# Preparation, sampling and the hand-over to the windows: rearranged loads and copies, offsets of three sets in one product

### Which function is being tuned?

```python
q = conv1x1(x, Wq, bq)                       # x is group-normalised, (128, 56*56) for an image
o = gelu(bn(dwconv3x3 three times, stride 2 (q)))      # 64 channels x 2 groups x 49 positions
o = conv1x1(o, off_w).reshape(Bg, 2, NS, NW)           # offsets of NS=784 samples for NW=49 windows
samp = bilinear(x, grid + tanh(o) * 2 / 56)            # (C, NW, NS), offsets of less than a pixel
k, v = conv1x1(samp, Wk, bk), conv1x1(samp, Wv, bv)
attn = softmax(einsum(q_window * SCALE, k) + bias)     # 8 heads, 64 queries x 784 samples for a window
x = x + conv1x1(attn @ v, Wp, bp)
t = t + attention(ln(t)); t = t + experts(ln(t))
```

### Which lines change?

Preparation: the image comes in seven transfers over two queues instead of two; ScalarE, not GpSimd, forms the tap diagonals, and loads two function tables by small activations; the subtractions of the query parts move from GpSimd to VectorE; the mean rows are written in strided groups, after all patches have come, and the store of the query parts moves into the sampling block. Sampling: with TURN = 3, one product gives the offsets of three sets (108 of 128 rows used), and one tanh covers them; the table that selects grows threefold. The bias table comes in four transfers issued by ScalarE within the sampling stage. ScalarE issues the direct copies; the last six sets are stored as three pieces, each contiguous. Products whose results nobody reads are added, five at the end of sampling and eight at the start of the windows. Windows: keys are projected two windows ahead (three before), and ScalarE issues the first window's key stack.

```diff
--- before.py
+++ after.py
...
-FULL = NS // STORE
-LEFT_OVER = NS - FULL * STORE
-OFFSETS = (SETS - 1) * SET + C
-STORES = FULL + 1
+FULL = 4
+ENDS, END_STORE = 3, 2 * SET
+SLACK = FULL * STORE + ENDS * END_STORE - NS
+TURN = C // SET
+TURNS = -(-SETS // TURN)
+OFFSETS = (TURNS - 1) * TURN * SET + C
...
+                for i in range(0, WH, 2):
+                    sp.dma_start(t[:, cols_of(i)], d["x_win"][:, cols_of(i)]).then_inc(x_in[i], DMA)
+                    if i == 0:
+                        sp.dma_start(ident[:], d["identity"]).then_inc(ident_in, DMA)
+                sp.dma_start(gmat[:], d["group_mean"]).then_inc(gmat_in, DMA)
                 front.load(sp, d)
                 front.load_means(sp)
-                sp.wait_ge(third_part, BY_DVE)
-                sp.wait_ge(third_by_dve, WH - BY_DVE)
-                sp.dma_start(d["qw_parts"].rearrange("p c t -> c p t"), parts).then_inc(front.q_stored, DMA)
             @block.gpsimd
...
-                pool.wait_ge(params_in, PARAMS * DMA)
-                pool.wait_ge(consts_in, 2 * DMA)
-                for n in range(3):
-                    shape = [C, TAPS, C]
-                    pool.tensor_tensor(diagonals[:, n], ident[:].unsqueeze(1).to_broadcast(shape),
-                                       taps[:, n].unsqueeze(2).to_broadcast(shape), ALU.mult).then_inc(diag_ok, 1)
-                for i in range(WH):
-                    cols = slice(i * ROWT, (i + 1) * ROWT)
-                    pool.wait_ge(first_part, i + 1)
-                    pool.tensor_tensor(q_win[:, cols], q_win[:, cols], parts[:, 0, cols], ALU.subtract).then_inc(rest_ok, 1)
-                    if 0 < i <= BY_DVE:
-                        third(pool, i - 1, third_part)
...
+                def rest(i):
+                    dve.wait_ge(first_part, i + 1)
+                    dve.tensor_tensor(q_win[:, cols_of(i)], q_win[:, cols_of(i)], parts[:, 0, cols_of(i)], ALU.subtract).then_inc(rest_ok, 1)
+
+                def third(i):
+                    dve.wait_ge(second_part, i + 1)
+                    dve.tensor_tensor(parts[:, 2, cols_of(i)], q_win[:, cols_of(i)], parts[:, 1, cols_of(i)],
+                                      ALU.subtract).then_inc(front.third_part, 1)
...
                 dve.wait_ge(conv_mm, 1)
                 dve.tensor_copy(c1[:, 1 + PE_ROWS:, 1:], conv_ps(RS - PE_ROWS, RS)).then_inc(conv_out, 1)
+                for i in range(EARLY):
+                    rest(i)
                 dve.wait_ge(conv_mm, 2)
                 dve.tensor_copy(c2[:, 1:, 1:], conv_ps(RS // 2, RS // 2)).then_inc(conv_out, 1)
-                for i in range(BY_DVE, WH):
-                    third(dve, i, third_by_dve)
+                for i in range(EARLY, WH):
+                    rest(i)
+                for i in range(WH):
+                    third(i)
...
+                for i in range(1, WH, 2):
+                    act.dma_start(t[:, cols_of(i)], d["x_win"][:, cols_of(i)]).then_inc(x_in[i], DMA)
+                    if i == 1:
+                        act.dma_start(taps[:], d["conv_taps"]).then_inc(taps_in, DMA)
+                act.dma_start(wq[:], d["wq_t"]).then_inc(wq_in, DMA)
+                for dst, src in ((small[:, 0:1], d["bq"]), (small[:, 1:2], d["gamma"]), (small[:, 2:3], d["beta"])):
                     act.dma_start(dst, src).then_inc(params_in, DMA)
-                act.dma_start(kept.bias[:], d["bias_table"]).then_inc(kept.bias_in, DMA)
...
+                act.wait_ge(ones_set, 1)
+                act.activation(func_sets[:, 0:1], ones[:, 0:1], ACT.Sqrt)
+                act.wait_ge(ident_in, DMA)
+                act.wait_ge(taps_in, DMA)
+                for n in range(3):
+                    for tap in range(TAPS):
+                        last = act.activation(diagonals[:, n, tap], ident[:], ACT.Copy, scale=taps[:, n, tap:tap + 1])
+                    last.then_inc(diag_ok, 1)
                 act.wait_ge(dve_done, TO_VAR)
                 act.activation(std[:], var[:], ACT.Sqrt).then_inc(gn_sqrt, 1)
+
+                act.activation(func_sets[:, 1:2], ones[:, 0:1], ACT.Gelu)
                 act.wait_ge(zeroed, 3)
                 act.wait_ge(params_in, PARAMS * DMA)
...
+                def second(i):
+                    act.wait_ge(rest_ok, i + 1)
+                    act.activation(parts[:, 1, cols_of(i)], q_win[:, cols_of(i)], ACT.Copy).then_inc(second_part, 1)
+
+                for i in range(EARLY):
+                    second(i)
                 act.wait_ge(conv_mm, 3)
                 act.wait_ge(features_zeroed, 1)
                 for g in range(GROUPS):
                     rows = slice(GC * g, GC * g + GC)
                     act.activation(front.by_group[rows, g], gps[rows, 0:NW], ACT.Gelu, bias=small[rows, 2:3],
                                    scale=small[rows, 3:4]).then_inc(feat_ready, 1)
+                for i in range(EARLY, WH):
+                    second(i)
...
-        self.select = m.sb("select_sample", [C, SHOTS, C])
-
+        self.select = m.sb("select_sample", [C, TURN, SHOTS, C])
...
-        yield from ((0, slice(32 * r, 32 * r + 3 * SC), slice(0, SHOTS)) for r in range(RS // (SHOTS * SC)))
-        for s in [RS - 1, *range(0, NS, RS)]:
-            q, i = divmod(s, SET)
-            r, k, j = i // (SHOTS * SC), i // SC % SHOTS, i % SC
-            step = SC if s == RS - 1 else 3 * SC
-            first = 32 * r + j + (step if s == 0 else 0)
-            yield q, slice(first, 32 * r + j + 2 * step + 1, step), slice(k, k + 1)
...
+        for r in range(RS // (SHOTS * SC)):
+            yield slice(32 * r, 32 * r + 3 * SC), slice(0, SHOTS)
+        shot, row = self.place(RS - 1)
+        yield slice(row, row + 2 * SC + 1, SC), slice(shot, shot + 1)
+        period = SET // math.gcd(SET, RS)
+        apart = period * RS // SET * SHOTS
+        for first in range(period):
+            shot, row = self.place(RS * first)
+            last = max(self.place(s)[0] for s in range(RS * first, NS, RS * period))
+            if first == 0:
+
+                yield slice(row + 3 * SC, row + 6 * SC + 1, 3 * SC), slice(shot, shot + 1)
+                shot += apart
+            yield slice(row, row + 6 * SC + 1, 3 * SC), slice(shot, last + 1, apart)
...
+        q, i = divmod(s, SET)
+        return SHOTS * q + i // SC % SHOTS, 32 * (i // (SHOTS * SC)) + i % SC
...
-            i = self.piece_of(q)
-            if i not in waited:
-                sp.wait_ge(self.patch_in[i], DMA)
-                waited.add(i)
-            n, count = len(range(*rows.indices(C))), shots.stop - shots.start
-            sp.dma_start(self.patch[rows, q, shots], self.mean_rows[0:n].unsqueeze(1).to_broadcast([n, count, C])).then_inc(self.patch_in[i], DMA)
+        for i in range(self.PIECES):
+            sp.wait_ge(self.patch_in[i], DMA)
+        shots_of = self.patch[:].rearrange("p q k c -> p (q k) c")
+        for rows, shots in self.beyond():
+            n, count = len(range(C)[rows]), len(range(SETS * SHOTS)[shots])
+            sp.dma_start(shots_of[rows, shots], self.mean_rows[0:n].unsqueeze(1).to_broadcast([n, count, C])).then_inc(self.means_in, DMA)
...
+                sp.wait_ge(front.third_part, WH)
+                sp.dma_start(d["qw_parts"].rearrange("p c t -> c p t"), front.q_parts[:]).then_inc(front.q_stored, DMA)
+                def wait_copied(sets):
+
                     sp.wait_ge(act_out, 2 * sets)
                     sp.wait_ge(dve_out, 2 * sets)
-                    count = STORE if u < FULL else LEFT_OVER
-                    sp.dma_start(kept.samp[:, 0:kept.DIRECT, STORE * u:STORE * u + count], out_sb[u % 2][:, 0:kept.DIRECT, 0:count]).then_inc(
-                        direct[u % 2], DMA)
-                    sp.dma_start(d["samples"][u] if u < FULL else d["samples_end"], out_sb[u % 2][:, :, 0:count]).then_inc(stored[u % 2], DMA)
+
+                for u in range(FULL):
+                    wait_copied(PER * (u + 1))
+                    sp.dma_start(d["samples"][u], out_sb[u % 2][:]).then_inc(stored[u % 2], DMA)
+                    if u == 1:
+                        kept.load_for_windows(sp, d)
+                for e in range(ENDS):
+                    wait_copied(PER * FULL + 2 * (e + 1))
+                    if e == ENDS - 1:
+                        sp.wait_ge(direct[0], DMA * len(STORED[0]))
+                        sp.wait_ge(direct[1], DMA * len(STORED[1]))
+                    sp.dma_start(d["samples_end"][e], end_sb[e]).then_inc(stored[e // 2], DMA)
             @block.gpsimd
...
-                        last = pe.matmul(ops[q % 2][:, QW * comp:QW * comp + QW], front.offw[:, comp, SET * q:SET * q + C],
+                        last = pe.matmul(ops[v % 2][:, QW * comp:QW * comp + QW], front.offw[:, comp, TURN * SET * v:TURN * SET * v + C],
                                          front.by_group[:].rearrange("p g n -> p (g n)"), start=True, stop=True)
                     last.then_inc(off_mm, 1)
```

(149 more changed lines are left out.)

77 lines of the change are left out of this document (35 added, 42 removed).

### What did one profiled run look like?

One profiled execution on the slowest core, in us unless ns is written; L12 is line 12 of the kernel. 1 busy time (PEld: TensorE's weight loads), 2 busy tenths in 40 slices (PEclk: granted clock), 3 DMA queues, 4 the chain that ended last, 5 costly groups with the idle time before them and its releaser, 6 DMA issues. The chain is left out here.

```text
span 1375.7 us, 27785 instructions; the slowest of 8 cores (1370.7 to 1375.7 us)
## 1 busy us (share of the span) xinstructions
PE 1264.2 (92%) x10686; PEld 701.8 (51%) x10686; DVE 983.4 (71%) x1925; ACT 817.8 (59%) x1409; POOL 217.2 (16%) x267
## 2 busy tenths in 40 slices
PE   4499399999999999999887899999999999989999
PEld 2477267777777777777552133333333333323444
DVE  6388367777777777777546888989879798824673
ACT  3277176666666666666442066666666766677542
POOL 5222233232223232222035000000000000000000
PEclk9799699999999999999877599999999999999999
DMA  9547985756666665755035000000000000001000
GB/s 288 168 185 264 257 216 155 189 148 176 167 166 160 173 164 157 185 151 134 2 95 162 31 1 7 1 7 1 7 4 5 19 1 18 1 7 30 6 7 12
DMA packets 114694, 134.97 MB, mean 98 GB/s; under 512 B 24488, under 2 KB 112087, under 8 KB 113151
## 3 DMA queue, kind: packets, MB, share of 16 engines
q1 hardware_dynamic: 113554, 126.89, 33.9%
q10 hardware_dynamic: 1008, 6.31, 1.4%
HBM read 41.15 MB, written 24.49 MB: 48 GB/s over the span
## 5 line engine op out<-in xcount | busy, mean ns | idle before, releaser
L1656 DVE TENSOR_REDUCE maxima_of_parts<-max_ps 128x1 f32<-128x448 f32 x686 | 383.7, 617 | 52.1 <-PE max_ps L1514 45.1
L1712 ACT ACTIVATE weights<-s_ps 128x768 f32<-128x768 f32 (+1 forms) x400 | 308.7, 823 | 146.6 <-PE s_ps L1529 146.0
L995 DVE CUSTOM_DVE_ANT_1 minus_logits<-logits_ps,bias_table 128x784 f32<-128x784 f32 x196 | 189.9, 970 | 78.3 <-PE logits_ps L873 78.3
L1514 PE MATMUL max_ps<-k_stack,q_stack 96*128 96x448 bf16 (+1 forms) x728 | 237.0, 378 | 3.1 <-DVE maxima_of_parts L1656 3.0
L1100 ACT ACTIVATE probs<-minus_logits,minus_max 128x784 f32<-128x784 f32 x196 | 185.3, 945 | 86.1 <-DVE minus_max L995 86.1
L1529 PE MATMUL s_ps<-q_stack,k_stack 99*128 99x384 bf16 (+1 forms) x800 | 197.2, 333 | 6.8 <-ACT weights L1712 5.9
L1542 PE MATMUL sums_ps<-weights,values 128*32 128x384 f32 (+1 forms) x1600 | 175.3, 510 | 0.7 <-ACT weights L1712 0.3
L763 DVE COPY probs_turned<-turned_ps 128x512 f32<-128x512 f32 x196 | 135.2, 690 | 48.8 <-PE turned_ps L897 48.8
L897 PE MATMUL turned_ps<-identity_w,probs 128*128 128x128 f32 x1176 | 163.6, 275 | 1.3 <-ACT probs L1100 0.9
L1514 PEld LDWEIGHTS max_ps<-k_stack,q_stack 96*128 96x128 bf16 (+1 forms) x728 | 66.6, 97 | 170.0 <-DVE maxima_of_parts L1656 133.1
L897 PEld LDWEIGHTS turned_ps<-identity_w,probs 128*128 128x128 f32 x1176 | 133.7, 141 | 32.3 <-issue 23.7
(11 more groups left out here) (220 smaller groups left out, 1417.8 us busy)
## 6 DMA issues: line engine op xcount, KB each, us to landing
k_window_stack<-k_window_parts SPq DMA_DIRECT2D x294, 196.0 KB, 3.8
samp<-scratch_samples SPq DMA_DIRECT2D x46, 360.0 KB, 3.0
scratch_samples<-samples_sb SPq DMA_DIRECT2D x3, 3528.0 KB, 12.7
scratch_samples<-parts_then_samples SPq DMA_DIRECT2D x2, 3528.0 KB, 13.7
bias_table<-in_bias_table ACTq DMA_DIRECT2D x1, 5408.0 KB, 28.9
q_window_stack<-scratch_qw_parts SPq DMA_DIRECT2D x42, 112.0 KB, 3.6
k_stack<-w SPq DMA_DIRECT2D x42, 112.0 KB, 2.3
patch<-in_patches SPq DMA_DIRECT2D x3, 1152.0 KB
```

What stands on the lines that cost most here:

```text
L995: dve.tensor_tensor_reduce(out=logit[:, g].rearrange("p (h r c) -> p h r c", h=2, c=RS), in0=wide_bank("logits", n, g)[:, :, 0:HS].rearran ...
L1514: last = pe.matmul(bank[size * place_of:size * place_of + size, 0:ROWT], qs[u][0:KD, j, first:first + size], ks[u][0:KD, j, keys], start=T ...
L1656: dve.tensor_reduce(most[:, half, i, kc:kc + 1], bank[:, 0:ROWT], AX.X, ALU.max).then_inc(max_out, 1)
L1712: act.activation(prob[:, k % RING, :, 0:width], sps[s % 2][:, :, 0:width], ACT.Exp, scale=float(HC ** -0.5)).then_inc(weights_ok, 1)
```

### What were the times without the change?

| | |
|---|---|
| median of three runs | 1429.83 us |
| lowest and highest | 1379.53 and 1470.16 us |
| profiled execution, time | 1377.52 us |
| profiled execution, span of its slowest core | 1375.7 us (cores 1370.7 to 1375.7) |
| TensorE busy | 1264.2 us, 92% |
| VectorE, ScalarE, GpSimd busy | 983.4, 817.8, 217.2 us |

### What did the forecast say?

TensorE, busy 70.3 of 71 us, was taken to bound sampling, with VectorE next at about 3.05 us a set. Terms 15 + 7 + 9 + 1 = 32 us off 1379.5 gave 1347.5; predicted 1347 us, range 1336 to 1362.

### Did it help?

Faster: a run takes 1.0% less time than it did.

The changed kernel takes 1364.9 us (median of four runs, 1361.03 to 1367.67); it stands to the kernel before as 0.9898, 95% interval 0.9885 to 0.9911. It is about 14 us faster, 1.0%, where 32 us were forecast. The ratio leaves out the runs in which one die was slower than the other, so it isn't taken against 1404.68 us, the median of the four runs before.

What follows compares the result with a forecast made beforehand.

Steps and rivals of the forecast that it cites:

- Preparation: Ahead of sampling: grouped mean-row copies, earlier patches and shorter convolution steps end the stage near 43 us, 15 us less.
- Sampling: Offset products: 22 become 8, freeing TensorE until VectorE's about 3.05 us a set shows; counted as 7 us less.
- Stage change: Last copy of samples to first window logits: earlier direct copies and key stacks, warm TensorE; 23.2 to 14 us, 9 less.
- The windows and all behind them: After the first window logits: a faster first window gives 1 us; windows, attention and experts behind it unchanged.
- The way feared to the other side: Each of 49 windows waits about a microsecond for keys, giving back 49 us, ending at 1396 us; slower had chance 0.05.

### Why was the prediction wrong?

The forecast was 1347 us; the time is 1364.9 us. Of four terms two came out, one had the wrong sign and one was three times too large.

- **Preparation, forecast 15 us less: right.** The first offset product comes 16.2 us earlier on average over the cores (58.2 to 42.0 us). The 14 grouped copies of the mean rows take 11.0 us where 32 took 22.6, and VectorE's convolution steps take 444 ns each where the median was 1218. The Trainium skill (SBUF — State Buffer, "SBUF: two separate sides") says that a VectorE instruction with two inputs in SBUF and a GpSimd instruction that reads SBUF lock each other out of a shared pair of ports for a whole instruction. The trace agrees: the slow steps of 1218 ns stood beside GpSimd instructions of 1.17 to 1.19 us, and the fastest of the sixteen took 441 ns before the change too.
- **Sampling, forecast 7 us less: wrong, and the main cause.** It took 5.3 us more on average (85.4 to 90.7 us) and 9.9 us more on the slowest core of the profiled run. The step that failed: TensorE, busy 70.3 of 71 us, was taken to limit the stage, so that the time freed on it would be gained until VectorE's pace is reached. The size was right where nothing disturbed it (3.35 us a set against 3.63, about 6 us in all), but the next limit was not VectorE: it was the transfers. A buffer of samples is wanted again after 13.4 us, while its store takes 14.3 to 14.5 us, and the small direct copy, now issued beside the store on another queue, 14.6 to 17.6 us where it took 2.6 to 2.8 us ahead of it; the bias table, moved into this stage, delays the first store. ScalarE waited 7.1 to 13.2 us on each core, first at 76 to 89 us and late at 120 to 136 us, with a short wait of up to 2.3 us between them on six. With half of each store left out the waits were gone, sampling took 82.7 us and the kernel 0.9828 of before. With three quarters of the bias table left out the first wait fell to 1.2 us or less on every core, the late one stayed, and sampling took 85.4 us. With the direct copy issued ahead of the store again, the late wait fell to 1.2 us or less, the first one was 3.6 to 5.9 us, and sampling took 87.5 us; the stage change gave back the 3 us. So the first wait needs the table, and the late one needs the copy beside the store.
- **The clock was not in the sum.** TensorE, no longer dense, was granted the lower clock (0.5, the level of 1.2 GHz) at the stage's start, to 56 us or later on six of eight cores, and again at 85 to 101 us, behind a wait for a buffer, on five; at 0.5 a set takes 4.5 us. With the offsets of one set at a time, and all else as changed, the clock stood at 1.00 from 48 to 124 us on every core and the kernel took 1360.35 us: the offset products put back cost nothing that could be measured, as the time that they take had been lost to waits and to the clock. With half of each store left out and five dense products more ahead of the stage, two cores kept the full clock and took 78.8 us for sampling, the others 82.2 to 85.8 us, so a low clock costs 3 to 7 us a core. Those 78.8 us are 6.6 us less than before the change: the 7 us of the forecast are there when neither a buffer nor the clock is missing. The low clock differs from core to core: in the profiled run the core with the least of it while sampling, 8.7 us, took 83.8 us, and the one with the most, 40.5 us, took 95.1 us. So the cores lie 7 to 16 us apart, and the slowest sets the time: 4.7 us behind the average core, where it was 2.1 and 3.1 us behind in two sets of runs of the kernel before.
- **Stage change, forecast 9 us less: a third of it came.** From the last copy to the first logits it is 20.6 us, 3.1 us less. The first projection starts 5.1 us behind the end of the last copy on the slowest core, where it started 7.7 us behind it. With the direct copies ahead of the stores again the stretch took 23.6 us, as before the change: the last store waits for the last direct copy, which then landed after 4.2 to 4.9 us on the two cores looked at instead of 2.2. So the gain came with how the direct copies are issued. The rest did not come, because the first window's key stack waits for its transfers (TensorE waits 4.6 us for it on the slowest core behind the dense products, 11.7 us on a core without them), which share the engines with the last store of 1764 KB, the queries and the second window's stack: between 150 and 160 us the share of the transfer engines is full. With half of each store left out the stretch took 19.4 us. The products that should keep TensorE warm kept its clock at 1.00 over the first projections but changed nothing in this stretch: without them it took 20.9 us.
- **The windows and all behind them, forecast 1 us less: right**, 1206.1 to 1204.7 us. The way feared to the other side, keys stacked two windows ahead being late, did not come.

In sum, over the average core: 16.2 - 5.3 + 3.1 + 1.4 = 15.4 us less. Some 2 us of it are lost again, as the slowest core moved away from the average.

With one set at a time sampling took 89.4 us where it took 85.4 us before the change, though the clock was full. Rows of its trace show why: ScalarE issues the direct copy, 0.71 us, and the tanh behind it is late, which holds TensorE up by 0.57 us behind each of five hand-overs, 2.8 us in all on every core; the late wait for a buffer adds 1.4 us. No run put the direct copy elsewhere in that kernel.

What stays open: what parts a core that keeps the clock from one that loses it, why the first wait grew with the direct copy ahead of the store, and what time the kernel takes with the direct copy ahead of the store and the bias table out of this stage.

### What carries over to other kernels?

Before an engine that limits a stage is relieved, write down the next limit with the transfers among the candidates: bytes a round, landing time of the largest, and how soon its buffer is wanted again. Here the slack was 14.5 us against 13.7, and a gain of 0.28 us a set used it up. A small copy that must land before its buffer is free goes ahead of the large store of that buffer. Work moved off a busy stage into another is paid there: three quarters of the bias table were worth 5.3 us of sampling. And a relieved TensorE can be granted a lower clock, which can take back all that the relief gave: sampling took 90.7 us with three sets in one product and 89.4 us with one.

### What did the runs show of the hardware?

- A copy of 216 KB issued from ScalarE in the same instant as a store of 3528 KB from SyncE landed with the store or behind it, after 14.6 to 17.6 us on the slowest core; issued ahead of it on SyncE's queue it took 2.6 to 4.8 us. With the store halved, to 1800 KB, the copy beside it landed after 7.9 to 8.3 us on the two cores looked at and the store after 7.1 to 8.0 us. The Trainium skill (DMA: Bandwidth & Descriptors, "Issuing engines are not separate DMA queues") says that transfers started by different engines run on the same sixteen engines and interleave. The trace agrees that they share; the second queue was no way past the store.
- With half stored and five dense products ahead of the stage, the granted clock still fell from 1.00 to about 0.5 on six of eight cores, on four of them at 56 us or later. On one of these TensorE had been busy 8.63 of the 12 us before and waited for no transfer; on a core with 8.99 us in the same stretch the clock stayed up.
- Taking work off TensorE cost it the clock: with three sets in one product it was at the lower level past 56 us on six of eight cores, with one set at a time it was at 1.00 from 48 us on all eight.
- A transfer issued by ScalarE held it for 0.71 us, which TensorE, waiting for the next tanh, paid with 0.57 us a time.
